# Halved scoring and weighing for tiles 1 and 2 of a graph attention stage, with weight parts and denominators moved behind

## The edit

Tiles 1 and 2 are now handled as tile 0 was: a semaphore of its own for the first three chunks of each, scores and weighing in two halves, and `gather_up` that waits for the halves one by one. For tiles 0 to 2 the weight parts come after both weighings, and on TensorE `to_slots(s + 1)`, with the denominators of tile s, comes after `gather_up(s)` (for s = 1 and 2 it stood before it). The start of each engine's order is folded into its loop.

```diff
@@ -87,7 +87,7 @@
 
         spare_nums = []
         INDIRECT = ("f_gathered", "f_rows_in", "f_row_in", "f_ys_in", "f_scattered", "g_rec_in0", "g_rec_in1", "g_rec_in2",
-                    "g_rec_early")
+                    "g_rec_early0", "g_rec_early1", "g_rec_early2")
 
         def sem(stack, name):
             handle = stack.enter_context(nc.semaphore(name))
@@ -1524,6 +1524,8 @@
     LASTSTEP = NT + 2
     FIRSTNORM = 8
     EARLY = CT // 2
+    SPLIT = 3
+    part = lambda t: t + min(t, SPLIT)
     with ExitStack() as ctx:
         def S(name):
             return sem(ctx, "g_" + name)
@@ -1561,7 +1563,7 @@
         MP = ctx.enter_context(nc.psum_tensor("MPg", [P, 2, 512], F32))
         OP = ctx.enter_context(nc.psum_tensor("OPg", [P, 2, 512], F32))
         rec_in = [S(f"rec_in{k}") for k in range(3)]
-        rec_early = S("rec_early")
+        rec_early = [S(f"rec_early{k}") for k in range(SPLIT)]
         (rows_ready, srcm_ready, here_full, here_used, slots_ready, args_ready, exp_ready, prod_ready, sum_full, h_ready,
          elu_parts, enc_ready, tr_full, tr_used, mm_full, mm_used, out_full, out_used, var_ready, inv_ready, normed,
          stored, cleared, chain) = (S(n) for n in (
@@ -1588,7 +1590,7 @@
                         out=G[t % 3][:, c, :], out_offset=None, in_=v["rec_dram"],
                         in_offset=bass.IndirectOffsetOnAxis(ap=nbr[:, t, c:c + 1].bitcast(U32), axis=0),
                         bounds_check=N - 1, oob_is_err=False
-                    ).then_inc(rec_early if t == 0 and c < EARLY else rec_in[t % 3], 16)
+                    ).then_inc(rec_early[t] if t < SPLIT and c < EARLY else rec_in[t % 3], 16)
             nc.gpsimd.memset(half, -0.5).then_inc(cleared, 1)
             pool.wait_ge(cleared, 1)
             for n, (a, b) in enumerate(norms):
@@ -1644,11 +1646,12 @@
             nc.scalar.activation(warm, ident[:, 0:1], ACT.Exp)
             keep_blocks(nc, act, v["mlp_jobs"], (MP[:, 0, :], MP[:, 1, :]), mlp_full, mlp_used)
             flatten(0)
-            weights(1, 0, 0, EARLY)
-            weights(2, 0, EARLY, CT)
             for s in range(LASTSTEP + 1):
-                if 1 <= s < NT:
-                    weights(s + 2, s, 0, CT)
+                if s < SPLIT:
+                    weights(part(s) + 1, s, 0, EARLY)
+                    weights(part(s) + 2, s, EARLY, CT)
+                elif s < NT:
+                    weights(part(s) + 1, s, 0, CT)
                 first = GROUPS[(s - 3) // 2] if s % 2 and 3 <= s <= NT else ()
                 rest = GROUPS[(s - 4) // 2] if s % 2 == 0 and 4 <= s <= NT + 1 else ()
                 w = max(len(first), len(rest)) * P
@@ -1708,10 +1711,10 @@
             def scores(t, c0, c1):
                 s, g = wgt[t % 2][:, c0:c1, :], G[t % 3][:, c0:c1, :]
                 dve.wait_ge(here_used, t + 1)
-                if t == 0 and c0 == 0:
-                    dve.wait_ge(rec_early, 16 * EARLY)
+                if t < SPLIT and c0 == 0:
+                    dve.wait_ge(rec_early[t], 16 * EARLY)
                 else:
-                    dve.wait_ge(rec_in[t % 3], 16 * (CT * (t // 3) + chunks(t) - (EARLY if t % 3 == 0 else 0)))
+                    dve.wait_ge(rec_in[t % 3], 16 * (CT * (t // 3) + chunks(t) - EARLY))
                 link(TT(s, g[:, :, D + HEADS:], here[:, c0:c1, 0:HEADS], ALU.add))
                 link(STT(s, s, 0.2, s, ALU.mult, ALU.max))
                 link(TT(s, s, here[:, c0:c1, HEADS:], ALU.subtract))
@@ -1791,27 +1794,25 @@
             nc.vector.tensor_copy(srcmb[:, :, 2, :], srcm[:, :, :]).then_inc(srcm_ready, 1)
             take_here(0)
             scores(0, 0, EARLY)
-            weigh(1, 0, 0, EARLY)
-            scores(0, EARLY, CT)
-            weigh(2, 0, EARLY, CT)
-            weight_parts(0)
-            make_slots(1)
-            take_here(1)
-            scores(1, 0, CT)
             link(TS(cnt3[:, 0:1], cnt3[:, 0:1], float(HEADS), None, ALU.is_ge))
             link(TS(cnt3[:, 1:2], cnt3[:, 1:2], 0.0, None, ALU.is_le))
             link(TS(cnt3[:, 2:3], cnt3[:, 2:3], float(SLOTS), cnt3[:, 1:2], ALU.is_le, ALU.mult))
             TT(flags[0:1, 1:2], cnt3[:, 0:1], cnt3[:, 2:3], ALU.mult)
-            for s in range(1, LASTSTEP + 2):
+            for s in range(LASTSTEP + 2):
                 if 2 <= s < NT + 2:
                     join(s - 2)
-                if s < NT:
-                    dve.wait_ge(exp_ready, s + 2)
+                if s < SPLIT:
+                    weigh(part(s) + 1, s, 0, EARLY)
+                    scores(s, EARLY, CT)
+                    weigh(part(s) + 2, s, EARLY, CT)
                     weight_parts(s)
-                    weigh(s + 2, s, 0, chunks(s))
-                    if s + 1 < NT:
-                        make_slots(s + 1)
-                if s <= NT:
+                elif s < NT:
+                    dve.wait_ge(exp_ready, part(s) + 1)
+                    weight_parts(s)
+                    weigh(part(s) + 1, s, 0, chunks(s))
+                if s + 1 < NT:
+                    make_slots(s + 1)
+                if 1 <= s <= NT:
                     divide(s - 1)
                 if s < NT:
                     take_here(s + 1)
@@ -1820,7 +1821,7 @@
                     dve.wait_ge(x1_in[t], 16)
                     link(TT(x1[:, t, :], x1[:, t, :], b4bc[:, :], ALU.add))
                 if s + 1 < NT:
-                    scores(s + 1, 0, CT)
+                    scores(s + 1, 0, EARLY if s + 1 < SPLIT else CT)
                 if s == NT + 1:
                     normalise(0)
                 done = GROUPS[(s - 5) // 2] if s % 2 and s >= 5 else GROUPS[-1] if s == NT + 3 else ()
@@ -1871,12 +1872,12 @@
                 last.then_inc(tr_full, 1)
 
             def gather_up(t):
-                pe.wait_ge(prod_ready, t + 2 if t else 1)
+                pe.wait_ge(prod_ready, part(t) + 1)
                 if t >= 2:
                     pe.wait_ge(h_ready, t - 1)
                 for c in range(chunks(t)):
-                    if t == 0 and c == EARLY:
-                        pe.wait_ge(prod_ready, 2)
+                    if t < SPLIT and c == EARLY:
+                        pe.wait_ge(prod_ready, part(t) + 2)
                     last = nc.tensor.matmul(Z[:, t % 2, :], slots[t % 2][:, c, :], G[t % 3][:, c, 0:D],
                                             start=(c == 0), stop=(c == chunks(t) - 1))
                 last.then_inc(sum_full, 1)
@@ -1933,13 +1934,11 @@
             pe.wait_ge(srcm_ready, 1)
             to_slots(0)
             pe.wait_ge(mlp_used, len(v["mlp_jobs"]))
-            gather_up(0)
-            to_slots(1)
-            for s in range(1, LASTSTEP + 1):
+            for s in range(LASTSTEP + 1):
                 if s % 2:
                     if 2 <= s < NT + 2:
                         flip(s - 2)
-                    if s < NT:
+                    if SPLIT <= s < NT:
                         to_slots(s + 1)
                     if 3 <= s <= NT:
                         first_layer((s - 3) // 2)
@@ -1965,6 +1964,8 @@
                         first_layer(len(GROUPS) - 1)
                     if g >= 0:
                         fourth_layer(g)
+                if s < SPLIT:
+                    to_slots(s + 1)
 
 
 def tail(nc, sem, v):
```

## The program it belongs to

```python
Wh = jnp.einsum('nf,hfd->hnd', x, W)
e_src = jnp.einsum('hnd,hd->hn', Wh, a1)
e_dst = jnp.einsum('hnd,hd->hn', Wh, a2)
e = jax.nn.leaky_relu(e_src[:, :, None] + e_dst[:, None, :], ALPHA)
e = jnp.where(adj[None] > 0, e, NEG)
att = jax.nn.softmax(e, axis=-1)
h = jnp.einsum('hnm,hmd->hnd', att, Wh)
h = jax.nn.elu(h)
enc = jnp.transpose(h, (1, 0, 2)).reshape(x.shape[0], -1)
out = jax.nn.relu(enc @ W1.T + b1)
out = jax.nn.relu(out @ W2.T + b2)
out = jax.nn.relu(out @ W3.T + b3)
out = out @ W4.T + b4
# the caller: x = layernorm(x + out)
```

## Where the time went without the edit

| | |
|---|---|
| median of 3 runs | 398.49 us (395.99 to 399.55) |
| the profiled execution: time, span | 392.72 us, 391.1 us |
| mean granted clock | 0.924 |
| PE / DVE / ACT / POOL busy | 80% / 69% / 42% / 52% |
| third stage | from 224.8 us of the span to its end |
| `g_G` DMA_INDIRECT x64 | 87.8 us busy, mean 1373 ns, 3.9 us to landing (median) |
| `g_G` weighing on DVE x12 | 36.0 us busy |

### One profiled run, no edit

How to read it: one execution, slowest core, us unless ns; L and a number is a source line. 1 busy time by engine, 2 the same in 40 slices (tenths; PEclk the granted TensorE clock), 3 DMA queues, 4 the chain that set the end, 5 groups by cost and what they waited for, 6 DMA issues and landing times. The chain is left out here.

```text
span 391.1 us, 5419 instructions
## 1 busy us (share of the span) xinstructions
PE 313.6 (80%) x1858; PEld 194.7 (50%) x1858; DVE 271.2 (69%) x660; ACT 165.9 (42%) x362; POOL 201.4 (52%) x169
## 2 busy tenths in 40 slices
PE   0469999999999999798754578298999899999940
PEld 0146456656655666553534353145645565564620
DVE  7895887458546867885874365777676989885680
ACT  2674775567475635260353051042434415144310
POOL 3687788788778700300101178888887886100110
PEclk9999999999999999999985657588999999999995
DMA  8975252333143211230240066665766656300330
GB/s 275 238 246 153 89 183 77 111 127 125 57 153 127 84 67 57 79 128 4 83 148 5 10 147 172 185 175 185 192 196 163 177 166 164 108 27 16 120 151 22
DMA packets 27070, 48.82 MB, mean 125 GB/s; under 512 B 10400, under 2 KB 11445, under 8 KB 27035
## 3 DMA queue, kind: packets, MB, share of 16 engines
q1 hardware_dynamic: 17150, 26.59, 20.8%
q0 software_dynamic: 8192, 18.96, 18.1%
q10 hardware_dynamic: 1692, 2.85, 1.9%
HBM read 37.08 MB, written 11.71 MB: 125 GB/s over the span
## 5 line engine op out<-in xcount | busy, mean ns | idle before, releaser
L404 POOL DMA_INDIRECT got<-in_adj,eidx x79 | 97.7, 1237 | 31.1 <-issue 23.8
L1587 POOL DMA_INDIRECT g_G<-node_records,nbr x64 | 87.8, 1373 | 21.5 <-issue 18.8
L1880 PE MATMUL Zg<-g_G,g_slots 128*128 128x512 f32 x128 | 60.4, 624 | 6.2 <-DVE g_G L1730 6.2
L655 PE MATMUL WP<-wcat,xT 128*128 128x264 f32 x176 | 42.0, 392 | 6.0 <-ACT xT L472 6.0
L1880 PEld LDWEIGHTS Zg<-g_G,g_slots 128*128 128x128 f32 x128 | 25.5, 202 | 34.4 <-issue 31.0
L655 PEld LDWEIGHTS WP<-wcat,xT 128*128 128x128 f32 x176 | 32.6, 190 | 12.9 <-ACT xT L472 7.9
L633 PE MATMUL FY<-mlpn,near 128*128 128x512 bf16 x121 | 31.7, 400 | 5.9 <-ACT mlpn L521 4.3
L1730 DVE TENSOR_TENSOR g_G<-g_G,g_wgt 128x3072 f32<-128x3072 f32 (+2 forms) x12 | 36.0, 2996 | 0.6 <-ACT g_wgt L1635 0.6
L867 DVE SCALAR_TENSOR_TENSOR nodes<-nodes,scale,ybuf 128x512 f32<-128x512 f32 x11 | 8.3, 753 | 34.4 <-ACT ybuf L491 34.4
L1621 ACT ACTIVATE g_o<-MPg,bias 128x256 f32<-128x256 f32 (+1 forms) x30 | 13.4, 455 | 42.3 <-PE MPg L1845 42.3
L633 PE MATMUL FY<-xmid,near 128*128 128x512 bf16 x121 | 28.3, 382 | 0.0
(11 more groups left out here) (324 smaller groups left out, 585.1 us busy)
## 6 DMA issues: line engine op xcount, KB each, us to landing
adjt<-in_adj SPq DMA_DIRECT2D x10, 677.0 KB, 4.4
node_records<-recb SPq DMA_DIRECT2D x10, 264.0 KB, 2.2
adj_x_rows<-ybuf ACTq DMA_DIRECT2D x10, 256.0 KB, 2.0
x_rows<-nodes SPq DMA_DIRECT2D x10, 256.0 KB
g_x<-x_rows SPq DMA_DIRECT2D x10, 256.0 KB, 3.0
nodes<-in_x SPq DMA_DIRECT2D x2, 1024.0 KB, 8.1
out<-g_x SPq DMA_DIRECT2D x1, 2048.0 KB
got<-in_adj,eidx POOLq DMA_INDIRECT x79
```

Source lines behind the costliest of these rows:

```text
L404: nc.gpsimd.indirect_dma_start(out=got[:, e:e + 1], out_offset=None, in_=adj.rearrange("a (b k) -> (a b) k", k=1), in_offset=bass.Indirect ...
L655: last = nc.tensor.matmul(WP[:, half, 0:HR], rows[:, f, :], wcat[:, f, half * HR:(half + 1) * HR], start=(f == 0), stop=(f == FT - 1))
L1587: nc.gpsimd.indirect_dma_start(out=G[t % 3][:, c, :], out_offset=None, in_=v["rec_dram"], in_offset=bass.IndirectOffsetOnAxis(ap=nbr[:, t, ...
L1880: last = nc.tensor.matmul(Z[:, t % 2, :], slots[t % 2][:, c, :], G[t % 3][:, c, 0:D], start=(c == 0), stop=(c == chunks(t) - 1))
```

## A guess before measuring

The prediction took GpSimd's stream of record gathers to bound the stage where the change acts. Saving 0.5 to 0.7 us for each of two tiles, some 1.2 us, gave 398.5 - 1.2 = 397.3 us, range 394.4 to 400.2.

## Measured

The kernel now needs 0.69% more time.

The changed kernel took 399.51 us (median of 12 runs, 396.17 to 404.95) against 396.43 us for the kernel before (12 runs, 393.18 to 399.55). The ratio is 1.0069 with a 95% interval of 1.0039 to 1.0099: slower by 2.7 us, between 1.5 and 3.9 us. It is taken over the fast runs, without one slow run of each kernel (404.95 and 399.55 us), and is not the quotient of the two medians, which is 1.0078.

The account below looks back on a forecast made before the run.

Parts of the forecast that it names:

- the gathers bind: Where the change acts, GpSimd's record gathers bound the stage; VectorE waits nine times for landed records, 17.1 us in all.
- what is won elsewhere turns into waits for records: Tiles 3 to 6 are scored only when their gathers land, so time VectorE and TensorE win earlier becomes longer waits.
- moving weight parts and denominators matters little: Tiles 1 and 2: moving these off the way to the row sum gains little, since little is on the path.
- The risk: Denominators and node scores behind row sums, half-weighings holding gathers: stream loses about 1 us, tile 3's scoring half; 400.0 us; over 1% slower: 0.07.
- the split saves 1.2 us of stalls for the gathers: Halved weighings of tiles 1 and 2 cut gather stalls by 0.5 to 0.7 us per tile, some 1.2 us.
- The reading behind the sum: A gather meeting a whole weighing takes 3.42 us, held by the 3.35 us weighing and 0.95 us slot operation behind it.
- TensorE passes on to the end what it gets at tile 6: After its 1.97 us wait TensorE runs nearly without a gap, so the some 1.2 us saved reaches the end.
- GpSimd issues without waiting for buffers: Where the change acts, GpSimd issues record gathers one behind another with no buffer waits; a free one takes 1.02 us plus 0.30 us issue.

## Review

### Why the prediction was wrong

The prediction forecast a small gain, 1.2 us of 398.5 us or 0.3%. Measured was a loss of 0.7% (interval 0.4 to 1.0%), so the direction was wrong. That 399.5 us lies between the 394.4 and 400.2 us that it gave speaks little for it: its starting point was the median of three runs, 398.5 us, and over twelve runs that kernel took 396.4 us.

The main cause: the change puts the next tile's node scores behind the whole row sum of the tile at hand, and that row sum is slow in this part of the kernel. With the order alone changed, tiles 1 and 2 weighed whole, the kernel took 1.5% longer than the kernel before (interval 1.05 to 1.95%; medians 404.7 and 397.1 us). With the halving alone and the old order it took 0.5% less (0.2 to 0.85%; median 396.5 us).

- **That the gathers bind, and that what is won elsewhere turns into waits for records.** Right for the kernel before, where VectorE waited 17.1 us for records, and right with the old order (11.0 us). In the changed kernel it no longer holds: 3.2 us are left, and VectorE waits 14.3 us for TensorE's `to_slots`. The prediction took the limit of the old order as the limit of the new one.
- **That moving weight parts and denominators matters little, since little of it is on the path.** This is the step that failed. `to_slots` carries two results: the denominators, which can wait, and the node scores of the next tile, without which that tile can't be scored. Behind the row sum they make a ring, score, weigh, row sum, `to_slots`, score, in which almost nothing of the next tile overlaps the row sum. Tiles 1 and 2 went through it in the time of the row sums (7.1 and 8.2 us) plus VectorE's work, and tile 3 was scored 45.1 us into the stage and not at 41.9 us.
- **The risk was named and under-sized.** For denominators and node scores behind the row sum the prediction gave tile 3 a delay of 0.5 us, 1 us more for the gathers, and a 7% chance that the kernel gets slower by over 1%. Tile 3 lost 3.3 us. No duration of a row sum stands behind the 0.5 us, though the trace of the kernel before had 7.27 us for tile 1's.
- **Why the row sums are slow.** TensorE waits for VectorE ahead of each of the first three row sums (3.6, 3.3 and 1.0 us), and the granted clock was 0.63, 0.83, 0.72 and 0.84 in the four stretches of 10 us over which they lie; 0.5 is the lower of its two levels, 1.2 GHz, and 1 is 2.4 GHz. Filling those waits with products that nobody reads brought the clock of the first two stretches to 0.93 and 1.00, the three row sums to 5.3 to 5.8 us, tile 3's scoring to 41.8 us, and the kernel to 0.3% below the kernel before (interval 0.8% below to 0.1% above). Cutting these row sums to two of six chunks took the loss away too, with the clock at 0.50 in the three stretches that hold them: 0.25% below (0.6% below to 0.1% above). Both kept VectorE's part of the new order, the weight parts behind the weighing. So the order makes the row sum a link of the chain and the low clock makes the link long; a shorter link, by either means, brings the time back. The Trainium skill, page "TensorE: Matmul & The Clock Gate", section "What's actually happening", says that the throttled state is the default and activity releases it; the run with the filled waits agrees, with 0.93 and 1.00 in place of 0.63 and 0.83.
- **That the split saves 1.2 us of stalls for the gathers, and that this reaches the end.** With halves and the old order the gathers of tiles 0 to 6 took 1.25 us less (14.45 us over 1.00 us each, before 15.7 us), and tile 6's last gather started 1.25 us earlier. This closeness is in part luck: at the weighings of tiles 1 and 2 themselves the stalls fell from 5.06 to 4.23 us, by 0.8 us, and the rest came from gathers of other tiles that met VectorE at other moments. The timed gain was 2.1 us (0.8 to 3.4 us), which holds 1.2 us. The reading behind the sum was off as well: a gather isn't held by the weighing and then by the slot operation, it ended 0.86 to 0.88 us after the weighing that it met, followed by a slot operation or not. The Trainium skill, "GPSIMD Engine Reference", "Specifications", has GpSimd share its SBUF interfaces with VectorE, with contention when VectorE's instruction has two SBUF inputs; the trace agrees: the weighing has two, and a gather that met a whole one took 3.42 us in place of 1.00 us.
- **That TensorE passes on to the end what it gets at tile 6.** Right, but it passed on the loss. In the changed kernel TensorE works without a gap from tile 3's denominators to the last tiles. The kernel before had one gap there, 1.97 us at tile 6, and the change used it up: tile 3's row sum started 3.14 us later, less 1.97 us that is 1.17 us, and the stage was 1.14 us longer. With the order alone the same sum is 7.58 less 1.97 us, 5.6 us, and the stage was 5.4 us longer.
- **That GpSimd issues without waiting for buffers.** That too was the old order's property. In the changed kernel tile 5's last gather started 4.8 us earlier than before, but then tile 6's first one waited 4.07 us for the row sum of tile 3, that tile's gathers met two weighings (2.21 and 4.07 us), and its last one started 0.9 us later than before. TensorE didn't wait for it in that execution. In a second one tile 8's records were late (3.25 us of waiting on VectorE, 1.29 us on TensorE), TensorE was granted 0.77 over 6 us there in place of 1.00, and the stage was 3.9 us longer.
- **What is not the cause.** The profiled spans differ by 6.9 us, but the stage began at 224.8 and at 230.5 us in two executions of the kernel before, with a stage of 166.3 us in both. No run shows the difference ahead of the stage to come from the change.

Left open: how often an execution loses 1 us and how often 4 us at the later tiles, as there are two profiles of the changed kernel. Which of TensorE's waits cost it its clock is open too: at tile 6 one of 1.97 us did not, and one of 2.10 us, with the halving alone, did, after which three groups took 1.7 us more than before. This is why that profile shows a stage only 0.4 us shorter.

### What to carry to other kernels

When a step is moved behind a long one on an in-order engine, list everything that the step delivers: here a bundle of matmuls served both a result that could wait and the inputs of the next tile, and only the first was free to move. Slack ("this engine waits for DMA anyway") belongs to the old order and has to be worked out again for the new one, with the durations that the long step has in that stretch, at its granted clock (here 7 to 8 us), and not its best ones (5.3 us). Where one engine then works without a gap to the end, the loss at the end is the delay of its first instruction there less the gaps that it had before: here 3.14 less 1.97 us. The halving and the reordering were separable, and only the halving paid.

### What the runs showed of the hardware

- The same row sum took 5.31 us at a granted clock of 1.00 and up to 8.3 us, waits inside included, in stretches of 0.63 to 0.84. Nine added 128x512 float32 products in TensorE's waits made the kernel about 1% faster than the same kernel without them (ratios 0.9967 and 1.0069 to the kernel before).
- A gather that met a VectorE instruction with both inputs in SBUF ended 0.86 to 0.88 us after that instruction: so did all 36 gathers of over 1.05 us in the first profiles of the two kernels, beside weighings, the slot operation and shorter operations (0.68 us) alike. Its length therefore follows from how much of the instruction was left: 2.30 us at a half weighing, up to 4.07 us at a whole one, 1.36 us near the end of one. The slot operation right behind a weighing added nothing to the gather that the weighing held. A gather beside an addition of 0.69 us with one input in PSUM took 1.00 us (301.30 and 301.45 us in the kernel before).
- The part of the program ahead of the stage took 224.8 and 230.5 us in two executions of the same kernel, with a mean granted clock of 0.96 and 0.92 over its first 224 us.
